# A graph layer and a routed expert layer on one core: the weight copies of the expert units move to ScalarE's queue, and nothing is prepared behind the last unit

## The edit

The sync engine issues no weight copies. ScalarE issues the four copies of unit u+1 in the middle of its step u, between the ReLU of layer 1 of unit u and the bias and high part of unit u+1. The loop of the units is cut in three parts (head, prepare, rest), so that the part that prepares a further unit is only run if there is one; the gather of the unit behind the last falls away as well. GpSimd does not wait any more, after each of the last scatters, until it has landed. Ahead of the third layer of the last unit TensorE runs 18 products that nobody reads (`idle`), into a bank that is free. `expert(u)` is read ahead of the wait in `out_unit`.

```diff
         def units_loop(engine, step, finish):
-            step(0, 0, 1, 0)
-            step(1, 1, 2, 0)
+            head, prepare, rest = step
+
+            def whole(u, X, Z, turn):
+                head(u, X)
+                prepare(u + 1, 1 - X, Z, turn)
+                rest(u, X)
+
+            whole(0, 0, 1, 0)
+            whole(1, 1, 2, 0)
             with engine.Fori(0, (UMIN - 2) // 6) as turn:
                 for i in range(2, 8):
-                    step(6 * turn + i, i % 2, (i + 1) % ROWS, 2 * turn + (i + 1) // ROWS)
+                    whole(6 * turn + i, i % 2, (i + 1) % ROWS, 2 * turn + (i + 1) // ROWS)
...
+            head(UMIN - 1, (UMIN - 1) % 2)
             many = engine.value_load(used[0:1, 0:1], min_val=UMIN, max_val=UMAX)
             with engine.If(many < UMIN + 1):
-                finish(UMIN - 1, 0)
+                rest(UMIN - 1, (UMIN - 1) % 2)
+                finish(UMIN - 1, (UMIN - 1) % 2)
             for u in range(UMIN, UMAX):
                 with engine.If(many > u):
-                    step(u, u % 2, (u + 1) % ROWS, (u + 1) // ROWS)
+                    prepare(u, u % 2, u % ROWS, u // ROWS)
+                    rest(u - 1, (u - 1) % 2)
+                    head(u, u % 2)
                     with engine.If(many < u + 2):
+                        rest(u, u % 2)
                         finish(u, u % 2)
...
 # sync engine
-            def copy_weights(u, X, layer):
-                e = sp.value_load(expert_of[0:1, bass.ds(u, 1)], min_val=0, max_val=NEXP - 1)
-                if after(u, 2):
-                    sp.wait_ge(u_l[layer], 2 * u - 2)
-                for split, unit_w in ((wh, w12h), (wl, w12l)):
-                    sp.dma_start(unit_w[:, X, layer].bitcast(fp32), split[:, bass.ds(e, 1), layer]...).then_inc(u_w[layer][X], 16)
...
-            units_loop(sp, sp_step, lambda u, X: None)
...
 # GpSimd
                 with gp.If(many > v):
                     scatter(v)
...
-                    gp.wait_ge(u_sc[v % 2], 16 * UT * (v // 2 + 1))
-            for X in range(2):
-                gp.wait_ge(u_sc[X], 16 * UT * ((UMIN + 1 - X) // 2))
...
 # ScalarE, unit_bias
                 act.sem_inc(t_act, 1)
+
+                for layer in range(2):
+                    for split, unit_w in ((wh, w12h), (wl, w12l)):
+                        nc.scalar.dma_start(unit_w[:, X, layer].bitcast(fp32), split[:, bass.ds(e, 1), layer]...).then_inc(u_w[layer][X], 16)
                 nc.scalar.activation(b12u[:, X], b12T[:, bass.ds(e, 1)].rearrange("p o l m -> p (o l) m"), ACT.Copy).then_inc(u_bias, 1)
...
 # TensorE
-            def idle(count):
+            def idle(count, into=7):
...
             def out_unit(u, X):
+                e = expert(u)
                 pe.wait_ge(u_h[1], 2 * u + 2)
-                e = expert(u)
...
+            def last_out(u, X):
+
+                idle(18, 2)
+                out_unit(u, X)
+
+            units_loop(pe, (pe_head, pe_prepare, pe_rest), last_out)
```

More of the change, by code:

```diff
@@ L820, in units_loop @@
         def units_loop(engine, step, finish):
-            step(0, 0, 1, 0)
-            step(1, 1, 2, 0)
+            head, prepare, rest = step
[5 more added lines that the diff above has]
+            whole(1, 1, 2, 0)
             with engine.Fori(0, (UMIN - 2) // 6) as turn:
                 for i in range(2, 8):
-                    step(6 * turn + i, i % 2, (i + 1) % ROWS, 2 * turn + (i + 1) // ROWS)
-            for u in range(2 + (UMIN - 2) // 6 * 6, UMIN):
-                step(u, u % 2, (u + 1) % ROWS, (u + 1) // ROWS)
+                    whole(6 * turn + i, i % 2, (i + 1) % ROWS, 2 * turn + (i + 1) // ROWS)
+            for u in range(2 + (UMIN - 2) // 6 * 6, UMIN - 1):
+                whole(u, u % 2, (u + 1) % ROWS, (u + 1) // ROWS)
+            head(UMIN - 1, (UMIN - 1) % 2)
             many = engine.value_load(used[0:1, 0:1], min_val=UMIN, max_val=UMAX)
             with engine.If(many < UMIN + 1):
-                finish(UMIN - 1, 0)
+                rest(UMIN - 1, (UMIN - 1) % 2)
+                finish(UMIN - 1, (UMIN - 1) % 2)
             for u in range(UMIN, UMAX):
                 with engine.If(many > u):
-                    step(u, u % 2, (u + 1) % ROWS, (u + 1) // ROWS)
+                    prepare(u, u % 2, u % ROWS, u // ROWS)
+                    rest(u - 1, (u - 1) % 2)
+                    head(u, u % 2)
                     with engine.If(many < u + 2):
+                        rest(u, u % 2)
                         finish(u, u % 2)
@@ L860, in _ @@
                     load_weights(g + 2)
-            sp.wait_ge(t_split, NEXP)
-            sp.wait_ge(t_units, 1)
-            sp.wait_ge(t_prod, 1)
-            def copy_weights(u, X, layer):
-                e = sp.value_load(expert_of[0:1, bass.ds(u, 1)], min_val=0, max_val=NEXP - 1)
-                if after(u, 2):
-                    sp.wait_ge(u_l[layer], 2 * u - 2)
-                for split, unit_w in ((wh, w12h), (wl, w12l)):
[L871 to L879, removed]
-            units_loop(sp, sp_step, lambda u, X: None)
             sp.wait_ge(t_due, 1)
@@ L941, in _ @@
                 gather(v)
-            for v in range(AHEAD, UMIN + 1):
+            for v in range(AHEAD, UMIN):
                 scatter(v - AHEAD)
@@ L945, in _ @@
             many = gp.value_load(used[0:1, 0:1], min_val=UMIN, max_val=UMAX)
-            for v in range(UMIN + 1, UMIN + AHEAD):
+            for v in range(UMIN, UMIN + AHEAD):
                 scatter(v - AHEAD)
-                with gp.If(many > v - 1):
+                with gp.If(many > v):
                     gather(v)
@@ L954, in _ @@
                     if v + AHEAD < UMAX:
-                        with gp.If(many > v + AHEAD - 1):
+                        with gp.If(many > v + AHEAD):
                             gather(v + AHEAD)
-                    gp.wait_ge(u_sc[v % 2], 16 * UT * (v // 2 + 1))
-            for X in range(2):
-                gp.wait_ge(u_sc[X], 16 * UT * ((UMIN + 1 - X) // 2))
         @block2.scalar
@@ L1029, in unit_bias @@
                 act.sem_inc(t_act, 1)
+                for layer in range(2):
+                    for split, unit_w in ((wh, w12h), (wl, w12l)):
+                        nc.scalar.dma_start(unit_w[:, X, layer].bitcast(fp32), split[:, bass.ds(e, 1), layer].rearrange("p o k n -> p (o k) n").bitcast(fp32)).then_inc(u_w[layer][X], 16)
                 nc.scalar.activation(b12u[:, X], b12T[:, bass.ds(e, 1)].rearrange("p o l m -> p (o l) m"), ACT.Copy).then_inc(u_bias, 1)
@@ L1048, in next_unit, with act_head, act_prepare, act_rest @@
                 high_part(u)
-            def act_step(u, X, Z, turn):
+            def act_head(u, X):
                 act.wait_ge(u_bias, u + 1)
                 relu_parts(u, X, 0)
-                if not isinstance(u, int) or u < UMAX - 1:
-                    next_unit(u + 1, 1 - X)
+            def act_prepare(u, X, Z, turn):
+                next_unit(u, X)
+            def act_rest(u, X):
                 relu_parts(u, X, 1)
@@ L1059, in _ @@
             act.wait_ge(t_units, 1)
+            act.wait_ge(t_prod, 1)
             next_unit(0, 0)
-            units_loop(act, act_step, lambda u, X: None)
+            units_loop(act, (act_head, act_prepare, act_rest), lambda u, X: None)
             act.wait_ge(t_gate, 1)
@@ L1281, in outputs, with dve_head, dve_prepare, dve_rest @@
                                             b3b[:, bass.ds(e, 1), :].to_broadcast([P, n, D]), ALU.add).then_inc(u_y, 1)
-            def dve_step(u, X, Z, turn):
+            def dve_head(u, X):
                 low_part(u, X, 0)
-                more = not isinstance(u, int) or u < UMAX - 1
-                if more:
-                    next_unit(u + 1, 1 - X)
+            def dve_prepare(u, X, Z, turn):
+                next_unit(u, X)
+            def dve_rest(u, X):
                 if after(u, 1):
@@ L1292, in _ @@
             next_unit(0, 0)
-            units_loop(dve, dve_step, outputs)
+            units_loop(dve, (dve_head, dve_prepare, dve_rest), outputs)
             lanes = [P] * (NB - 1) + [LASTP]
@@ L1376, in _ @@
             spin = identf[:].bitcast(fp16)
-            def idle(count):
+            def idle(count, into=7):
                 for _ in range(count):
-                    nc.tensor.matmul(bank[7][:, 0:2 * P], spin[:, 0:P], spin, start=True, stop=True)
+                    nc.tensor.matmul(bank[into][:, 0:2 * P], spin[:, 0:P], spin, start=True, stop=True)
             idle(30)
@@ L1419, in out_unit, with pe_head @@
                     last.then_inc(u_l3, 1)
-            def pe_step(u, X, Z, turn):
+            def pe_head(u, X):
                 pe.wait_ge(u_w[0][X], 32 * (u // 2) + 32)
@@ L1424, in pe_step, with pe_prepare, pe_rest @@
                 layer_unit(u, X, 0)
-                if not isinstance(u, int) or u < UMAX - 1:
-                    rows_unit(u + 1, Z, turn)
+            def pe_prepare(u, X, Z, turn):
```

(7 more changed lines are left out.)

## The program it belongs to

```python
# x: (3125, 256) after the graph layer; features = layernorm(x)
rh = relu(features @ router_w1 + router_b1)
expert_logits = softmax(rh @ router_w2 + router_b2)
top_w, top_i = top_k(expert_logits, 2)
routing_weights = softmax(top_w)
h1 = relu(einsum('bsd,edh->bseh', features, expert_w1) + expert_b1)
h2 = relu(einsum('bseh,ehf->bsef', h1, expert_w2) + expert_b2)
expert_out = einsum('bsef,efo->bseo', h2, expert_w3) + expert_b3
x = x + sum over the two chosen of routing_weight * expert_out
```

## The kernel as it stood

| what | value |
| --- | --- |
| time, median of three runs | 498.51 us |
| the profiled execution's own time | 500.03 us |
| span of its profile | 498.2 us |
| TensorE busy, mean granted clock | 392.5 us, 0.928 |
| ScalarE busy | 289.4 us |
| window 411.9 to 455.4 us: TensorE busy, ScalarE busy, granted clock | 43.46 us, 30.40 us, 1.00 |
| the same window: DMA share, rate | 0.76, 248 GB/s |
| first and last layer-1 product that reads `w12h` | 322.7 and 455.6 us |
| ScalarE waiting for layer 2 of a unit, 310 to 450 us | 33.7 us in 17 waits |

### Profiler output for the unedited kernel

The page is one execution under the profiler, slowest core; times in us unless marked ns, Lnnn a source line. Parts: engine busy times, 40 slices in busy tenths (PEclk is TensorE's granted clock), DMA queues, the critical chain, the costliest instruction groups (busy, mean ns, idle before and its releaser), DMA issues. The chain is left out here.

```text
span 498.2 us, 9194 instructions
## 1 busy us (share of the span) xinstructions
PE 392.5 (79%) x3015; PEld 329.1 (66%) x3016; DVE 335.5 (67%) x1013; ACT 289.4 (58%) x592; POOL 157.2 (32%) x178
## 2 busy tenths in 40 slices
PE   0027889999999999999468855899999999999300
PEld 0014668777787777778466544688989999999300
DVE  5999987766766866862386859455555555566553
ACT  4599555655655656542187633177657667766813
POOL 1400000000000000000078900647777777776400
PEclk9999999999999999999868875899999999999755
DMA  8705000000000000000148400777677677777878
GB/s 280 161 6 198 0 1 1 2 1 1 2 1 2 1 1 1 0 2 1 48 146 286 158 11 1 224 228 245 224 255 242 221 267 236 244 256 240 296 234 292
DMA packets 39877, 62.50 MB, mean 125 GB/s; under 512 B 9156, under 2 KB 23976, under 8 KB 39703
## 3 DMA queue, kind: packets, MB, share of 16 engines
q1 hardware_dynamic: 33188, 42.43, 25.4%
q0 software_dynamic: 5936, 16.29, 10.9%
q10 hardware_dynamic: 706, 3.20, 1.9%
HBM read 26.37 MB, written 14.56 MB: 82 GB/s over the span
## 5 line engine op out<-in xcount | busy, mean ns | idle before, releaser
L651 PE MATMUL psZ<-C,xs 128*128 128x320 f16 (+1 forms) x1000 | 157.4, 299 | 5.0 <-ACT C L320 4.1
L320 ACT ACTIVATE C<-psC 128x500 f16<-128x500 f32 (+1 forms) x157 | 91.7, 589 | 78.3 <-PE psC L623 76.4
L651 PEld LDWEIGHTS psZ<-C,xs 128*128 128x128 f16 x1000 | 92.5, 99 | 33.2 <-ACT C L320 5.7
L462 DVE TENSOR_TENSOR oh_lo<-iota_h,kT 128x512 f16<-128x512 f16 x157 | 65.7, 419 | 23.0 <-PE psC L623 22.0
L928 POOL DMA_INDIRECT frows<-f_d,gidx_all x60 | 58.0, 966 | 44.1 <-DVE gidx_all L1225 26.1
L902 POOL IOTA lane_i<- 128x128 int32 x1 | 0.2, 234 | 220.3 <-POOLq L717 220.3
L623 PE MATMUL psC<-oh_key,oh_lo 128*128 128x125 f16 x625 | 63.1, 229 | 6.5 <-DVE oh_key L463 6.0
L937 POOL DMA_INDIRECT y_d<-ybuf,sidx_all x57 | 56.8, 996 | 28.1 <-issue 15.5
L463 DVE TENSOR_TENSOR oh_key<-key_no,kT 128x512 f16<-128x512 f16 x157 | 65.5, 417 | 0.0
L623 PEld LDWEIGHTS psC<-oh_key,oh_lo 128*128 128x128 f16 x625 | 47.5, 102 | 21.6 <-DVE oh_key L463 7.6
L1042 ACT ACTIVATE h2h<-bank,b12u 128x384 fp32r<-128x384 f32 x38 | 22.1, 582 | 38.2 <-PE bank L190 37.9
(11 more groups left out here) (236 smaller groups left out, 791.5 us busy)
## 6 DMA issues: line engine op xcount, KB each, us to landing
w12h<-wh SPq DMA_DIRECT2D x40, 256.0 KB
w12l<-wl SPq DMA_DIRECT2D x40, 256.0 KB
wraw<-in_L_ffn_expert_w SPq DMA_DIRECT2D x18, 256.0 KB, 4.3
f_d<-ybuf SPq DMA_DIRECT2D x6, 512.0 KB, 3.3
xx<-in_x ACTq DMA_DIRECT2D x4, 640.0 KB, 7.9
agg<-y_d SPq DMA_DIRECT2D x4, 640.0 KB, 6.8
yrows<-y_d SPq DMA_DIRECT2D x4, 640.0 KB, 6.1
out<-xx SPq DMA_DIRECT2D x4, 640.0 KB
```

Source lines behind the costliest of these rows:

```text
L320: nc.scalar.activation(C[:, g % 2, :, FILL * RW * f:FILL * RW * f + RW * wins].rearrange("p h (j r) -> p h j r", r=RW), psC[fill_no(g, f) ...
L462: nc.vector.tensor_tensor(into[0], nos[0].to_broadcast([P, FILL, runs[0], REP]), lo_.to_broadcast([P, FILL, runs[0], REP]), ALU.is_equal)
L651: ins = nc.tensor.matmul(psZ[h][:, 0:n], xs[:, p, i, P * h:P * h + P], C[:, g % 2, i, 0:n], start=(p == 0 and i == 0), stop=(p == 1 and i ...
```

## Expected

It took TensorE to bound the unit loop at 7.40 us, with ScalarE becoming about 0.3 us longer through the copy issues. Its sum was 498.5 + 5 + 4 - 5.5 = 502 us, slower, between 493 and 512.

## Timing with the edit

Slower: a run takes 1.6% more time than it did.

The changed kernel takes 507.46 us (median of 4 runs, 506.95 to 509.12) where the kernel before takes 497.63 us beside it; the ratio is 1.0161, with a 95% interval from 1.0127 to 1.0195. It is slower. The profiled execution took 509.12 us, with a span of 507.2 us, against 500.03 and 498.2 us before.

A forecast was written before the change was run, and what follows sets the result against it.

The forecast's parts named there:

- step 5: Unit loop: TensorE busy without a gap, 7.40 us a unit; the expert number's early read helps only behind the last unit.
- step 3: Output tables: the first table is loaded earlier, off the critical path, which may add 0.5 us of gain in contention.
- the 4 us for the landing: Unit loop: copies start later and share DMA engines with gathers and scatters, adding 0.2 us a unit, about 4 us.
- the gain behind the loop: Behind the last unit: earlier scatter 4 us, no twentieth unit prepared about 1 us, contention 0.5 us; 5.5 us in the sum.

## Review

### Why the prediction was right in its direction, and which of its terms were off

The main cause of the outcome is the time that ScalarE's queue spends on issuing the four weight copies of a unit. With the copies alone put back on the sync engine, early, the changed kernel took 0.9932 of the kernel before, and with them on ScalarE 1.0161: 2.3% of 500 us, about 11 us. The rest of the change is a small gain. The move does two things at once: it occupies ScalarE, and it makes the copies land later. In the even part of the loop (345 to 421 us) it is the first that sets the unit: the line of the four issues has 26.4% of the chain of work there, and no landing of a copy is in it. The second limit is close behind. With only two of the issues on ScalarE the issues have 3.1% of the chain and the landings 18.2%, and a unit (mean of units 4 to 14) still takes 7.33 us, against 7.64 with four issues and 7.01 with none; the whole takes 505.93 us, 1.0107 of the kernel before. GpSimd's six issues, 7.69 us a unit, are no slower than the changed loop, but they do not set it there: behind the same six issues the loop ran at 7.01 us a unit in this stretch with the copies on the sync engine.

1. The prediction put four issues, 2.26 us, into ScalarE's idle time of 1.98 us a unit, found that they do not fit, and gave 0.3 us a unit, 5 us, for it. The mechanism held: the issues leave ScalarE without work for 2.45 us, its idle time ahead of the second-layer ReLU is gone, and TensorE waits for the low parts that follow ScalarE's high parts. The size was near for reasons that it did not have. In the even part a unit takes 7.64 us in place of 7.41, 0.23 us more; the first 16 units together lose 6.5 us, 2.6 of it in the first four and 1.6 in the last two. The four issues took 2.50 us in the loop and not 2.26, which was measured at the start of the kernel, from the first one's start to the last one's end. And TensorE's own period fell at the same time to about 7.0 us (step 5), so ScalarE with the issues is 0.6 us a unit behind what the rest of the loop can do, twice the 0.3 us. A kernel with four issues on ScalarE, the first-layer weights a unit earlier and one more register load took 516.35 us: it had 0.6 us more on ScalarE and 0.56 us more a unit, and no wait for a copy in 345 to 440 us. The Trainium skill says of issuing DMAs from several engines, on its page "DMA: Bandwidth & Descriptors", section "Issuing engines are not separate DMA queues", that this saves only the issuing sequencer's time, "which is usually small relative to the DMA itself". The traces agree: one issue takes about 0.56 us and a pair of copies 3 us and more to land, and the two queues of the sync engine and ScalarE have 27.3% of the DMA engines' time before and 26.7% after. Yet here it is the sequencer's time that decides, 2.5 us in a unit of 7.6.

2. It added 4 us for weights that land late in every unit. This step failed: in the even part of the loop no wait is ended by a copy, and with the first-layer copies a whole unit earlier the loop became slower (8.27 us a unit), not faster. Two such limits are not added: the later of them sets the unit. TensorE waited for a copy ahead of only three units, near the loop's end: 0.74, 0.27 and 2.64 us, the last of them beside the table loads. The landing is the limit right behind: with only two issues on ScalarE, TensorE did wait for copies 6 times in 330 to 440 us, and with the four copies issued late by the sync engine the unit took 8.65 us and the whole 519.34 us.

3. It counted the early load of the first output table as a gain of 0.5 us in contention. The sign was wrong: the table loads began at 446.99, while ScalarE's copies, now issued just in time, still had two units to serve. One copy took 5.04 us to land, TensorE idled 2.64 us and then ran at the lower clock for a while, and these two units took 19.0 us instead of 14.4. Of that excess, the loads held back until the last unit's first layer took away 2.6 us, but 1.25 us of it came back behind the loop, and the whole time did not move (509.04 us, ratio 1.0168). So the collision is no main cause. The other 2 us of the excess were there without the collision; in that kernel's trace 0.77 us of them is ScalarE standing idle ahead of its issues in the first of the two units, where a run-time branch and register loads stand in its program, and 0.62 us is TensorE waiting for a copy in the second. No run takes these away one by one. With all copies on the sync engine the two units took 16.2 us.

4. It gave 5.5 us of gain behind the last unit: 4 us from an earlier last scatter, 1 us from preparing no further unit and the 0.5 us of step 3. From the last first-layer ReLU to the end 1.9 us came. The scatter's issue followed the end of the low part by 477.25 - 474.23 = 3.02 us instead of 469.48 - 463.29 = 6.19, a gain of 3.2 us where 4 had been forecast. Ahead of it 18 products that nobody reads kept TensorE busy, and the third layer's products started 0.12 us apart against 0.21 before. No run separates these products from the dropped wait and the early read. The missing preparation brought nothing (7.95 us from the last first-layer ReLU to the end of the low part, 7.92 before): TensorE now waited 0.85 us for the low parts of the unit before. And the scatter needed 484.37 - 477.25 = 7.1 us until the tables could load, against 475.31 - 469.48 = 5.8, with table loads beside it (none of this was taken apart by a run).

5. It saw the early read of the expert's number only behind the loop, and took TensorE to be busy without a gap. The gap is in the loop: between the transposes and the third layer TensorE stood idle for up to 0.4 us a unit (2.3 us in 7 waits of 345 to 421 us), and without it units 4 to 14 take 7.01 us each instead of 7.41. In the changed kernel this is hidden, since ScalarE is the later one. In the kernel before, this line alone gave 0.9974 (0.9942 to 1.0006), not told from no change: GpSimd, at 7.69 us a unit for its six issues, then becomes what the last units wait for.

The direction of the forecast owes something to luck. Without the 4 us for the landing, which did not come in this form, its sum would have been 498.5 + 5 - 5.5 = 498 us, no change. That term was too large by 4 us and the gain behind the loop by 3.6 us, with opposite signs, so the two errors nearly cancelled. What remains to the measured 507.5 us is 1.5 us in the first 16 units and 4.7 us in the two units beside the table loads, for which it had no term.

### What to carry to other kernels

An idle share of an engine is not free time for a queue's work: set the gap in the unit (here 2.0 us) against the whole of the issues, start to start, and all that stands behind them in that engine's order. Moving issues off an idle engine (the sync engine) onto one with 2 us of slack in 7 cost this loop 0.6 us a unit, and it also takes their lead away: copies issued a unit ahead do not feel a burst of other loads, and copies issued just in time do. Where several engines run within half a microsecond of each other in a loop, a gain on one is worth only the distance to the next: here TensorE 6.98, ScalarE with the issues 7.64, GpSimd 7.69 us a unit.

### What the runs showed of the hardware

- Most copy issues of 256 KB on ScalarE's queue took 0.50 to 0.57 us, and 0.60 to 0.67 us from start to start. Single ones took 1.49 us (349.70) and 1.40 us (452.02); the first of these had no table load beside it, and its cause was not found.
- The first-layer pair of copies, 512 KB, was in place 3.0 us behind its first issue in a unit of the changed kernel (410.54 to 413.55), about 4.4 us when issued late by the sync engine, and 5.65 us beside the first table loads (450.03 to 455.68), with gathers and scatters on the same DMA engines each time.
- GpSimd's indirect gathers and scatters of 128 rows follow each other at 1.28 us where nothing else holds them up, of which 0.30 us is idle time between two; six of them make 7.69 us, whether a unit takes 7.4 us or 7.0.
